# Attention heads: the next head's front put between the current head's softmax steps, with doubled per-head buffers, one projection bank and bf16 masks

## The chip, the cores and the metric

The kernel runs on the 8 cores of one Trainium2 chip. Every core runs the same program on its own 1,024 of the 8,192 tokens, and the cores exchange nothing. The metric is the device time of the slowest core in microseconds (us). A core has five engines: TensorE (PE) multiplies matrices, VectorE (DVE) and ScalarE (ACT) work element by element, GpSimd (POOL) and SyncE (SP) serve here to issue DMAs.

## What is computed

One transformer layer on x of shape (2, 4096, 2048): an attention block and a feed-forward block, each between two layernorms and with a residual.

```python
def attn(hidden):                         # 16 heads of 128, window 128, blocks of 16 tokens
    q  = rope(rmsnorm(hidden @ Wq + bq))             # per head
    ck, cv = keys, values of 256 entries, one per 16 tokens     # shared by the heads
    cs = where(cmask, q @ ck.T * scale, -1e9)
    sink_s = q @ sink_k[h] * scale
    a  = softmax(concat([cs, sink_s]))
    ctx_c = a[..., :C] @ cv + a[..., C:] * sink_v[h]
    lk = rope(rmsnorm(hidden @ Wlk + blk)); lv = hidden @ Wlv + blv   # per head
    ctx_l = softmax(where(lmask, q @ lk.T * scale, -1e9)) @ lv  # the last 128 tokens
    return (0.5 * (ctx_c + ctx_l)) @ Wo + bo
def ffn(x):
    gate, up = split(x @ ternary_quant(w_gate_up).T)
    return rms_norm(silu(gate) * up) @ ternary_quant(w_proj).T
x = x + layernorm(attn(layernorm(x)))
x = x + layernorm(ffn(layernorm(x)))
```

## The kernel before

The program is written as one list of instructions per engine. `Sched.op` and `Sched.dma` append to an engine's list, with the semaphore values to wait for; the waits stand ahead of the instruction in the same list. So the order of the work on each engine is the order in which the Python code emits it. DMAs stand in the lists of the engines that issue them: the weight slabs (`aslab`) on SP, the transposing loads of the quantization (`wt`) on ACT, its stores (`whatw`) on POOL. A `Bank` is one PSUM bank with its writer and readers: `wr_waits` gives what a new writer has to wait for.

The stages follow each other: casts of the weights to bf16 by DMA, layernorm and compressed entries of all 4,096 tokens of a batch, layernorm of the core's own 1,152 tokens, the loop over 16 heads, the output projection, the feed-forward block, the last layernorm.

The ternary quantization of the feed-forward weights runs beside the stages before the feed-forward block: 384 tiles of 128x1024, emitted by `pump_quant(n)`. For each tile `emit_qA` issues the transposing DMA (line 350), takes absolute values on DVE (L354), and computes group means and their broadcast through PE and ACT, twice (L362, L366, L370, L375). `emit_qB` of the tile before does the rest on DVE (L391 to L401). The last 48 tiles fall into the loop over the heads.

In that loop a head has a front and eight softmax steps, one for each chunk of 128 tokens.

- The front: `emit_proj` for q (two blocks of 512 columns, 16 matmuls each, L702, evacuated by ACT in L710); `emit_rms_rope` on q (square on ACT L719, sums on PE L726 and DVE L731, Sqrt on ACT L736, reciprocal on DVE L739, broadcast on PE L744 and DVE L748, scaling L752, the rotation L758 to L775); the same two for lk (blocks of 512, 512 and 128 columns); `emit_proj` for lv; nine transposes of lv (L797, L801); the sink scores (L807 to L836).
- The steps: `emit_scores(cch)` writes the scores of a chunk to bkSC or bkMS (L843, L847). `emit_chain(cch, P)` does the softmax: masks (L861, L864), maximum (L868, L871), Exp on ACT (L874, L877, L880), sums and reciprocal (L883, L886), scaling on ACT (L888, L891), transposes on PE (L901, L906) and their copies (L910, L912), the products with the values (L918 to L930), and the merge (ACT L934, DVE L938).

The scores of chunk k+1 are emitted ahead of the step of chunk k. `pump_quant(6)` follows every second chunk. The front of head h+1 is emitted behind the last step of head h. A projection's blocks go to bkA0 and bkA1 by turns; the rope uses bkMS and bkTF, as the quantization does.

Of the kernel before, what the change touches and what calls it, by code (L numbers as in the profile page):

```python
# [8 lines left out]
F32 = mybir.dt.float32  # L9
# [122 lines left out]
def build_program():  # L132
# [3 lines left out]
    def ext(name, shape, dtype=F32):  # L136
        return nc.dram_tensor(name, list(shape), dtype, kind="ExternalInput").ap()
# [5 lines left out]
    cmv = ext("cm", [NCH, 128, C]); lmv = ext("lm", [2, 128, 256])  # L143
# [80 lines left out]
    sb_cmask = sba("sb_cmask", [128, NCH, C], F32)  # L224
    sb_lmask = sba("sb_lmask", [128, 2, 256], F32)
# [33 lines left out]
    sb_lkr = sba("sb_lkr", [128, TEXT], BF16, at=a); a += TEXT * 2  # L259
    sb_lv = sba("sb_lv", [128, TEXT], BF16, at=a); a += TEXT * 2  # L260
    sb_lvT = sba("sb_lvT", [128, 9, 128], BF16, at=a); a += 9 * 128 * 2
    sb_qr = sba("sb_qr", [128, TOK], BF16, at=a); a += TOK * 2
# [7 lines left out]
    sb_evf = sba("sb_evf", [128, 512], F32)  # L270
    sb_sc = sba("sb_sc", [128, 2, 512], F32)
    sb_esc = sba("sb_esc", [128, 2, 512], F32)
# [4 lines left out]
    sb_snk = sba("sb_snk", [128, 20], F32)  # L277
# [409 lines left out]
    def emit_proj(Wsrc, cast_tok, h, bias_col, c0, ncol, out_f32, deps, out_bf=None):  # L687
        slab = next_slab()
        t_sl = Sc.dma("aslab", lambda e, slab=slab: e.dma_start(
            out=sb_wsl[:, slab, :, :],  # L690
            in_=Wsrc[:, h * 128:(h + 1) * 128].rearrange("(k p) n -> p k n", p=128)),
            waits=slab_cons[slab] + [cast_tok])
        slab_cons[slab] = []
        ev_toks = []
        for nb in range((ncol + 511) // 512):
            f0 = nb * 512
            cw = min(512, ncol - f0)
            bank = bkA0 if nb % 2 == 0 else bkA1
            w0 = bank.wr_waits() + [t_sl] + deps
            last = None  # L700
            for kd in range(16):
                last = Sc.op("tensor", lambda e, kd=kd, f0=f0, cw=cw, slab=slab, b=bank: e.matmul(  # L702
                    b.t[:, 0:cw], sb_wsl[:, slab, kd, :],
                    sb_xnT[:, kd, c0 + f0:c0 + f0 + cw],
                    start=(kd == 0), stop=(kd == 15)),
                    waits=w0 if kd == 0 else [], sig=(kd == 15))
            bank.set_writer(last)
            slab_cons[slab].append(last)
            dst = out_f32 if out_bf is None else out_bf
            tev = Sc.op("scalar", lambda e, f0=f0, cw=cw, dst=dst, b=bank: e.activation(  # L710
                dst[:, f0:f0 + cw], b.t[:, 0:cw], AF.Identity, bias=bias_col),
                waits=bank.rd_waits())
            bank.add_reader(tev)
            ev_toks.append(tev)
        return ev_toks
# [63 lines left out]
    prev_qr_cons, prev_lkr_cons, prev_lv_cons = [], [], []  # L779
    last_cmm3 = [None]  # L780
    for h in range(NH):
        q_ev = emit_proj(wbf_q, qcast_a["q"], h, sb_bqT[:, h:h + 1], 128, TOK,
                         sb_qf, BAR1 if h == 0 else [])
        qr_toks = emit_rms_rope(TOK, 128, sb_cols[:, 3:4], sb_qr,
                                q_ev + prev_qr_cons)
        prev_qr_cons = []
        lk_ev = emit_proj(wbf_lk, qcast_a["lk"], h, sb_blkT[:, h:h + 1], 0, TEXT,
                          sb_qf, qr_toks)
        lkr_toks = emit_rms_rope(TEXT, 0, sb_cols[:, 4:5], sb_lkr,
                                 lk_ev + prev_lkr_cons)  # L790
        prev_lkr_cons = []
        lv_ev = emit_proj(wbf_lv, qcast_a["lv"], h, sb_blvT[:, h:h + 1], 0, TEXT,
                          None, lkr_toks + prev_lv_cons, out_bf=sb_lv)
        prev_lv_cons = []
        lvT_toks = []
        for j in range(9):
# [4 lines left out]
            te = Sc.op("vector", lambda e, j=j: e.tensor_copy(  # L801
                sb_lvT[:, j, :], bkTB.t[:, 0:128]), waits=bkTB.rd_waits())
            bkTB.add_reader(te)
            lvT_toks.append(te)
            prev_lv_cons.append(tm)

        t_sr0 = Sc.op("tensor", lambda e, h=h: e.matmul(  # L807
            bkMS.t[0:1, 0:512], sb_sinkT[:, h:h + 1], sb_qr[:, 0:512],
# [4 lines left out]
            waits=bkMS.rd_waits())  # L813
        bkMS.add_reader(t_se0)
        t_sr1 = Sc.op("tensor", lambda e, h=h: e.matmul(
            bkMS.t[0:1, 0:512], sb_sinkT[:, h:h + 1], sb_qr[:, 512:1024],
# [7 lines left out]
            sb_u[0:1, 0:TOK], sb_row[0:1, 0:TOK]), waits=[t_se0, t_se1] + lkr_toks)  # L824
        snk_evs = []
        for cch in range(NCH):
# [5 lines left out]
            tev = Sc.op("vector", lambda e, cch=cch: e.tensor_copy(  # L832
                sb_snk[:, cch:cch + 1], bkTB.t[:, 896:897]), waits=bkTB.rd_waits())
            bkTB.add_reader(tev)
            snk_evs.append(tev)
        t_nsk = Sc.op("vector", lambda e: e.tensor_scalar(  # L836
            sb_snk[:, 8:16], sb_snk[:, 0:8], -1.0, None, ALU.mult), waits=snk_evs)

        def emit_scores(cch):
            q0 = cch * 128  # L840
            par = cch % 2
            P = bkSC if par == 0 else bkMS
            mm1 = Sc.op("tensor", lambda e, q0=q0, b=P: e.matmul(  # L843
                b.t[:, 0:256], sb_qr[:, q0:q0 + 128], sb_ckr[:],
                start=True, stop=False),
                waits=P.wr_waits() + qr_toks + ckcv_toks + lkr_toks, sig=False)
            mm2 = Sc.op("tensor", lambda e, q0=q0, b=P: e.matmul(  # L847
                b.t[:, 256:512], sb_qr[:, q0:q0 + 128], sb_lkr[:, q0:q0 + 256],
                start=False, stop=True), waits=[])
            P.set_writer(mm2)  # L850
            prev_qr_cons.append(mm2)
            prev_lkr_cons.append(mm2)
            return P

        def emit_chain(cch, P):
# [15 lines left out]
            t_mf = Sc.op("vector", lambda e, cch=cch, stc=stc: e.tensor_scalar(  # L871
                stc[:, 0:1], stc[:, 0:1], sb_snk[:, 8 + cch:9 + cch], None, ALU.min),
                waits=[t_mx, t_nsk])
# [6 lines left out]
            t_es = Sc.op("scalar", lambda e, cch=cch, par=par, stc=stc: e.activation(  # L880
                sb_snk[:, 16 + par:17 + par], sb_snk[:, cch:cch + 1], AF.Exp,
                bias=stc[:, 0:1]), waits=[t_mf] + esg[par])
            t_sa = Sc.op("vector", lambda e, par=par, stc=stc: e.tensor_tensor(  # L883
                stc[:, 2:3], stc[:, 2:3], sb_snk[:, 16 + par:17 + par], ALU.add),
# [9 lines left out]
            t_ak = Sc.op("vector", lambda e, par=par, stc=stc: e.scalar_tensor_tensor(  # L894
                sb_ask[:, par:par + 1], sb_snk[:, 16 + par:17 + par], 1.0,
                stc[:, 4:5], ALU.mult, ALU.mult), waits=[t_rc] + askg[par])
            esg[par] = [t_sa]
            tts = []
            tt = None
            for r in range(4):  # L900
# [26 lines left out]
            l1 = Sc.op("tensor", lambda e, par=par, cch=cch, b=X: e.matmul(  # L927
                b.t[:, 128:256], sb_lvT[:, cch, :], sb_attT[:, par, 256:384],
                start=False, stop=False), waits=lvT_toks, sig=False)
            l2 = Sc.op("tensor", lambda e, par=par, cch=cch, b=X: e.matmul(  # L930
                b.t[:, 128:256], sb_lvT[:, cch + 1, :], sb_attT[:, par, 384:512],
                start=False, stop=True), waits=[])
            X.set_writer(l2)
            t_m1 = Sc.op("scalar", lambda e, par=par, b=X: e.activation(  # L934
# [12 lines left out]
        chain_g = [[], []]  # L947
        esg = [[], []]
        att_g = [[], []]
        askg = [[], []]  # L950
        mtg = [[], []]
        pend = []
        for cch in range(NCH + 1):
# [5 lines left out]
            if cch % 2 == 0:  # L959
                pump_quant(6)  # L960
# [231 lines left out]
def _host_inputs(inputs, core):  # L1192
# [18 lines left out]
    for cch in range(NCH):  # L1211
# [11 lines left out]
        "cktcc": cktcc_, "cktns": cktns_, "cm": cmask, "lm": lmask,  # L1223
# [36 lines left out]
```

## Time and profile before

| | |
|---|---|
| time, median of 2 runs | 11,060.0 us (11,055.4 to 11,064.7) |
| the profiled execution | 11,091.9 us, span of its slowest core (core 3) 11,090.3 us |
| other cores' spans | 10,995.4 to 11,072.2 us |
| PE, DVE, ACT busy over the span | 35%, 28%, 17% |
| the loop over the heads | about 4,763 to 7,957 us of the span |
| TensorE's mean granted clock on the cores | 0.765 to 0.781 |

The profile is one execution on the slowest core. Busy time is the time in which an engine executes; register, branch, semaphore and DMA-issuing instructions aren't counted. A line of a timeline gives the start in us, the duration in us, engine, source line, operation, the tile written <- the tiles read, shapes, a count, and in brackets how long the engine was idle before it and on what it waited. The granted clock is the share of TensorE's full speed.

### The profile page before, as it was taken

What the parts mean: (1) busy time and instruction counts of PE and PEld (TensorE: products, weight loads), DVE (VectorE), ACT (ScalarE), POOL (GpSimd) and SP (SyncE); (2) the same over time, 40 slices, a digit from 0 to 9 for tenths busy, and PEclk for the clock granted to TensorE, in tenths of its full rate; (3) what the DMA queues carried; (4) which work ended last, traced back from release to release, by engine and by line L of the source; (5) the groups of instructions that cost most, each with busy time, mean ns of one, the idle gap of its engine ahead of it and who ended that gap; (6) DMA issues with size and microseconds to landing.
All of it is one profiled execution on the core that took longest, in us unless ns stands there. A gap on an engine that the chain in (4) does not pass through costs nothing.

```text
span 11090.3 us, 62098 instructions; the slowest of 8 cores (10995.4 to 11090.3 us)
## 1 busy us (share of the span) xinstructions
PE 3918.2 (35%) x13190; PEld 1330.1 (12%) x13190; DVE 3130.5 (28%) x7044; ACT 1894.9 (17%) x3387; POOL 265.0 (2%) x409
## 2 busy tenths in 40 slices
PE   0000022222222222233333343433333387569853
PEld 0000000000000000000011111111111133223321
DVE  0000244444444444433333333333201300000002
ACT  0000232232323222222212112121100100000000
POOL 0000000000000000000000000000000000000000
PEclk9999999999999965555555555555566688788776
DMA  9999722222222222211100000000011344234423
GB/s 100 111 109 108 103 66 63 69 63 68 63 67 63 59 63 65 61 39 38 38 10 10 8 10 10 10 10 6 11 28 53 106 114 108 77 89 114 101 77 126
DMA packets 1226709, 692.15 MB, mean 62 GB/s; under 512 B 1085805, under 2 KB 1185526, under 8 KB 1210358
## 3 DMA queue, kind: packets, MB, share of 16 engines
q0 software_dynamic: 39776, 236.85, 13.8%
q10 hardware_dynamic: 1000448, 302.06, 11.9%
q1 hardware_dynamic: 186134, 149.28, 4.6%
q8 instruction: 133, 2.18, 0.1%
q14 instruction: 218, 1.79, 0.1%
HBM read 587.24 MB, written 270.53 MB: 77 GB/s over the span
## 4 chain that ended last, share of the span: by engine, by line
PE 27%; DMA 23%; DVE 15%; ACT 12%; another core or an unknown queue 11%; issue 9%; ACTq 1%; DVEq 1%; SPq 0%; POOL 0%; POOLq 0%
DMA sb_wt<-wbf_gu 8%; DMA sb_wsl<-whatT_gu 5%; PE pbA L1126 5%; PE pbA L1080 5%; PE pbA L702 4%; DMA sb_wt<-wbf_p 4%; ACT sb_shs L366 4%; PE ptrf L370 4%; DMA ffnsc<-sb_mtmp 3%; DVE sb_row L739 2%; PE pmisc L362 2%; ACT sb_shf L375 2%; PE pbA L980 2%; DMA aosc<-sb_mtmp 1%
## 5 line engine op out<-in xcount | busy, mean ns | idle before, releaser
L362 PE MATMUL pmisc<-sb_absq,sb_I 128*2 128x512 bf16 x768 | 449.8, 586 | 1908.9 <-DVE sb_absq L354 1908.9
L366 ACT ACTIVATE sb_shs<-pmisc 2x512 bf16<-2x512 f32 x768 | 450.8, 587 | 1977.2 <-PE pmisc L362 1943.7
L370 PE MATMUL ptrf<-sb_shs,sb_E 2*128 2x512 bf16 x768 | 446.5, 581 | 638.7 <-ACT sb_shs L366 638.7
L1080 PE MATMUL pbA<-sb_xn2T,sb_wsl 128*128 128x512 bf16 x2048 | 529.1, 418 | 159.0 <-DMA sb_wsl<-whatT_gu 159.0
L354 DVE TENSOR_SCALAR sb_absq<-sb_wt 128x1024 uint16<-128x1024 uint16 x384 | 163.6, 426 | 1449.5 <-DMA sb_wt<-wbf_gu 933.8
L375 ACT ACTIVATE sb_shf<-ptrf 128x512 bf16<-128x512 f32 x768 | 458.8, 597 | 652.7 <-PE ptrf L370 648.3
L401 DVE SCALAR_TENSOR_TENSOR sb_what<-sb_mq,sb_ssq 128x512 bf16<-128x512 bf16 x768 | 531.8, 692 | 109.8 <-DVE sb_ssq L397 69.7
L1126 PE MATMUL pbA<-sb_hh,sb_wsl 128*128 128x512 bf16 x2048 | 552.3, 441 | 20.1 <-DMA sb_wsl<-whatT_p 17.8
L702 PE MATMUL pbA<-sb_xnT,sb_wsl 128*128 128x512 bf16 (+1 forms) x2048 | 490.5, 411 | 106.7 <-DVE sb_qr L775 54.1
L1090 PE MATMUL pbB<-sb_xn2T,sb_wsl 128*128 128x512 bf16 x2048 | 515.1, 410 | 0.0
L512 PE MATMUL pmisc<-sb_stat,sb_patt 128*8 128x1 f32 x64 | 6.0, 163 | 1437.1 <-ACT sb_stat L509 1437.1
L433 DVE TENSOR_REDUCE sb_stat<-sb_xc 128x1 f32<-128x2048 f32 x41 | 93.3, 2276 | 1264.8 <-DMA sb_xc<-xb 1258.5
L1100 DVE TENSOR_TENSOR sb_hh<-pbB,sb_evf 128x512 bf16<-128x512 f32 x128 | 88.5, 691 | 1094.1 <-PE pbB L1090 1094.1
L397 DVE TENSOR_TENSOR sb_ssq<-sb_sgq,sb_shf 128x512 uint16<-128x512 uint16 x768 | 326.6, 425 | 83.5 <-DVE sb_sgq L394 3.2
L901 PE MATMUL ptrb<-sb_idbf,sb_attbf 128*128 128x128 bf16 x512 | 95.0, 288 | 719.3 <-ACT sb_attbf L888 689.7
L391 DVE TENSOR_TENSOR sb_mq<-sb_absq,sb_shf 128x512 bf16<-128x512 bf16 x768 | 323.7, 422 | 41.7 <-DVE sb_what L401 1.8
L362 PEld LDWEIGHTS pmisc<-sb_absq,sb_I 128*2 128x2 bf16 x768 | 60.7, 79 | 2247.7 <-issue 2247.7
L744 PE MATMUL ptrf<-sb_row,sb_onesr 1*128 1x512 f32 (+1 forms) x160 | 142.7, 993 | 359.9 <-DVE sb_row L739 309.4
L1097 ACT ACTIVATE sb_evf<-pbA 128x512 f32<-128x512 f32 x128 | 76.4, 597 | 1098.4 <-PE pbA L1080 1098.3
L1080 PEld LDWEIGHTS pbA<-sb_xn2T,sb_wsl 128*128 128x128 bf16 x2048 | 205.9, 104 | 481.5 <-issue 392.4
L1126 PEld LDWEIGHTS pbA<-sb_hh,sb_wsl 128*128 128x128 bf16 x2048 | 222.9, 110 | 339.1 <-issue 232.5
L702 PEld LDWEIGHTS pbA<-sb_xnT,sb_wsl 128*128 128x128 bf16 x2048 | 210.3, 113 | 386.1 <-issue 304.5
(188 smaller groups left out, 4541.0 us busy)
## 6 DMA issues: line engine op xcount, KB each, us to landing
sb_wsl<-whatT_gu ACTq DMA_DIRECT2D x256, 512.0 KB, 5.8
wbf_gu<-Wgu POOLq DMA_DIRECT2D x4, 16384.0 KB, 313.4
whatT_gu<-sb_what POOLq DMA_DIRECT2D x256, 256.0 KB, 3.2
wbf_p<-Wp POOLq DMA_DIRECT2D x4, 8192.0 KB, 272.2
sb_xc<-xb SPq DMA_DIRECT2D x32, 1024.0 KB, 5.1
whatT_p<-sb_what POOLq DMA_DIRECT2D x128, 256.0 KB, 4.2
sb_xc<-xo SPq DMA_DIRECT2D x17, 1024.0 KB, 6.8
wbf_q<-Wq POOLq DMA_DIRECT2D x1, 8192.0 KB, 230.6
```

Of the source, the lines that this page charges most:

```text
L362: tm = Sc.op("tensor", lambda e, fs=fs, sl=sl: e.matmul(bkMS.t[0:2, 0:512], sb_I2[:], sb_absq[:, sl, fs:fs + 512], start=True, stop=True), ...
L366: tse = Sc.op("scalar", lambda e, ssl=ssl: e.activation(sb_shs[:, ssl, :], bkMS.t[0:2, 0:512], AF.Identity), waits=bkMS.rd_waits() + gsrin ...
L370: tex = Sc.op("tensor", lambda e, ssl=ssl: e.matmul(bkTF.t[:, 0:512], sb_E2[:], sb_shs[:, ssl, :], start=True, stop=True), waits=bkTF.wr_w ...
L375: tshf = Sc.op("scalar", lambda e, ssl=ssl: e.activation(sb_shf[:, ssl, :], bkTF.t[:, 0:512], AF.Identity), waits=bkTF.rd_waits() + shf_co ...
L391: tmq = Sc.op("vector", lambda e, fs=fs, sl=sl, ssl=ssl: e.tensor_tensor(sb_mq[:, 0, :], sb_absq[:, sl, fs:fs + 512], sb_shf[:, ssl, :], A ...
L397: tss = Sc.op("vector", lambda e, q2=q2, ssl=ssl: e.tensor_tensor(sb_ssq[:, 0, :], sb_sgq[:, 0, :], sb_shf[:, ssl, :].bitcast(U16), ALU.bi ...
L401: twh = Sc.op("vector", lambda e, fs=fs, w3=w3, q2=q2: e.scalar_tensor_tensor(sb_what[:, w3, fs:fs + 512], sb_mq[:, 0, :], 2.0, sb_ssq[:, ...
L702: last = Sc.op("tensor", lambda e, kd=kd, f0=f0, cw=cw, slab=slab, b=bank: e.matmul(b.t[:, 0:cw], sb_wsl[:, slab, kd, :], sb_xnT[:, kd, c0 ...
L739: t_rc2 = Sc.op("vector", lambda e: e.reciprocal(sb_row[0:1, 0:ncol], sb_row[0:1, 0:ncol]), waits=[t_sd])
L1080: lastg = Sc.op("tensor", lambda e, kd=kd, sl=sl, hoff=hoff, b=bg: e.matmul(b.t[:, 0:512], sb_wsl[:, sl * 2, kd, :], sb_xn2T[:, kd, hoff:h ...
L1090: lastu = Sc.op("tensor", lambda e, kd=kd, sl=sl, hoff=hoff, b=bu: e.matmul(b.t[:, 0:512], sb_wsl[:, sl * 2 + 1, kd, :], sb_xn2T[:, kd, ho ...
L1126: last = Sc.op("tensor", lambda e, kd=kd, wsrc=wsrc, b=bank: e.matmul(b.t[:, 0:512], wsrc, h_tile(kd), start=(kd == 0), stop=(kd == 63)), ...
```

## The change

The front becomes a generator, `front_gen(h)`, that stops after each of its seven parts: q projection, q rope, lk projection, lk rope, lv projection, transposes of lv, sink. Head 0's front is emitted whole before the loop. Then, in head h, each of the nine rounds emits the scores of chunk cch, the step of chunk cch-1, one part of the front of head h+1, and two quantization tiles. Tiles that a front writes and the steps read (sb_qr2, sb_lkr2, sb_lvT2, sb_snk) have two copies. All blocks of a projection go to bkA0; the odd chunks' scores move from bkMS to bkA1. To make room in SBUF, the masks and sb_esc become bf16 (the host sends bf16 masks), and sb_evf shares its place with sb_sc.

```diff
-    cmv = ext("cm", [NCH, 128, C]); lmv = ext("lm", [2, 128, 256])
+    cmv = ext("cm", [NCH, 128, C], BF16); lmv = ext("lm", [2, 128, 256], BF16)
...
-    sb_cmask = sba("sb_cmask", [128, NCH, C], F32)
-    sb_lmask = sba("sb_lmask", [128, 2, 256], F32)
+    sb_cmask = sba("sb_cmask", [128, NCH, C], BF16)
+    sb_lmask = sba("sb_lmask", [128, 2, 256], BF16)
...
+    sb_qr2 = sba("sb_qr2", [128, 2, TOK], BF16, at=a); a += 2 * TOK * 2
...
+    sb_evf = sba("sb_evf", [128, 512], F32, at=sc_at)
+    sb_esc = sba("sb_esc", [128, 2, 512], BF16)
...
+    sb_snk = sba("sb_snk", [128, 2, 20], F32)
+    sb_lkr2 = sba("sb_lkr2", [128, 2, TEXT], BF16)
+    sb_lvT2 = sba("sb_lvT2", [128, 2, 9, 128], BF16)
...
-            bank = bkA0 if nb % 2 == 0 else bkA1
+            bank = bank_fixed or (bkA0 if nb % 2 == 0 else bkA1)
...
-    for h in range(NH):
+    def front_gen(h):
+        hs = h % 2
...
         q_ev = emit_proj(wbf_q, qcast_a["q"], h, sb_bqT[:, h:h + 1], 128, TOK,
-                         sb_qf, BAR1 if h == 0 else [])
+                         sb_qf, deps0, bank_fixed=bkA0)
+        yield
+        qr_toks = emit_rms_rope(TOK, 128, sb_cols[:, 3:4], sb_qr2[:, hs, :], q_ev)
+        yield
         lk_ev = emit_proj(wbf_lk, qcast_a["lk"], h, sb_blkT[:, h:h + 1], 0, TEXT,
-                          sb_qf, qr_toks)
+                          sb_qf, qr_toks + prev_lkr_cons[hs], bank_fixed=bkA0)
+        prev_lkr_cons[hs] = []
+        yield
+        lkr_toks = emit_rms_rope(TEXT, 0, sb_cols[:, 4:5], sb_lkr2[:, hs, :], lk_ev)
+        yield
         lv_ev = emit_proj(wbf_lv, qcast_a["lv"], h, sb_blvT[:, h:h + 1], 0, TEXT,
-                          None, lkr_toks + prev_lv_cons, out_bf=sb_lv)
+                          None, lkr_toks + prev_lv_cons[hs], out_bf=sb_lv,
+                          bank_fixed=bkA0)
+        yield
...
+        front_state[hs] = {"qr": qr_toks, "lkr": lkr_toks, "lvT": lvT_toks,
+                           "nsk": [t_nsk], "qf_free": lkr_toks}
+        yield
...
+    for h in range(NH):
+        hs = h % 2
+        fs = front_state[hs]
...
+        gen_next = front_gen(h + 1) if h + 1 < NH else None
...
-            P = bkSC if par == 0 else bkMS
+            P = bkSC if par == 0 else bkA1
...
         for cch in range(NCH + 1):
             if cch < NCH:
                 pend.append((cch, emit_scores(cch)))
             if len(pend) > (1 if cch < NCH else 0):
                 c0_, P0_ = pend.pop(0)
                 emit_chain(c0_, P0_)
-            if cch % 2 == 0:
-                pump_quant(6)
+            gen_next = run_gen(gen_next)
+            pump_quant(2)
+        while gen_next is not None:
+            gen_next = run_gen(gen_next)
```

## Rows read from the trace of the kernel before

**Rows 1.** The page, part 1: busy us (share of the span) and instructions of each engine.
```profile
PE 3918.2 (35%) x13190; PEld 1330.1 (12%) x13190; DVE 3130.5 (28%) x7044; ACT 1894.9 (17%) x3387; POOL 265.0 (2%) x409
```

**Rows 2.** Busy time by stretch: us; then each engine's busy us, granted clock, DMA.
```profile
4763.00:7957.00 3194.00, 1178.43 (x4400) 430.81 (x4400) 1142.21 (x2483) 655.57 (x1439) 42.68 (x49) 0.56 0.07 16
...
7364.60:7538.60 174.00, 67.72 (x264) 26.25 (x263) 59.69 (x128) 34.19 (x78) 0.00 (x0) 0.56 0.04 9
```

**Rows 3.** Waits in 4763 to 7957: who waited for whom: total us, times, longest.
```profile
PE ptrb L901 <- ACT sb_attbf L888: 689.7, 128, 6.4
...
ACT sb_qf L710 <- PE pbA L702: 596.2, 80, 26.5
...
PE ptrf L744 <- DVE sb_row L739: 309.4, 32, 10.1
```

**Rows 4.** Timeline (start, us, engine, line, tiles, idle before): between two steps.
```profile
6006.23 0.29 DVE L938 SCALAR_TENSOR_TENSOR sb_merged<-pbB,sb_mtmp 128x128 bf16<-128x128 f32 x1 [1.50 <-ACT sb_mtmp L934]
...
6008.59 0.51 ACT L874 ACTIVATE sb_esc<-sb_sc,sb_stat 128x256 f32<-128x256 f32 x1 [2.46 <-DVE sb_stat L871]
```

**Rows 5.** Timeline: the table load before the first Exp of a head.
```profile
7366.68 1.28 ACT L874 ACT_TABLE_LOAD   x1 [18.80 <-DVE sb_stat L871]
...
7367.97 0.51 ACT L874 ACTIVATE sb_esc<-sb_sc,sb_stat 128x256 f32<-128x256 f32 x1
```

**Rows 6.** Timeline: one head, its steps' end and the next head's front.
```profile
7364.41 0.17 DVE L836 TENSOR_SCALAR sb_snk<-sb_snk 128x8 f32<-128x8 f32 x1 [0.43 <-DVE sb_snk L832]
...
7432.61 9.04 PE L702 MATMUL pbA<-sb_xnT,sb_wsl 128*128 128x512 bf16 x32
...
7433.39 0.29 DVE L938 SCALAR_TENSOR_TENSOR sb_merged<-pbB,sb_mtmp 128x128 bf16<-128x128 f32 x1 [1.50 <-ACT sb_mtmp L934]
...
7458.80 2.04 PE L744 MATMUL ptrf<-sb_row,sb_onesr 1*128 1x512 f32 x2 [1.05 <-DVE sb_rsqb L748]
...
7468.24 0.42 DVE L775 COPY sb_qr<-sb_qs 64x1024 bf16<-64x1024 bf16 x1
...
7468.81 11.38 PE L702 MATMUL pbA<-sb_xnT,sb_wsl 128*128 128x512 bf16 x48 [3.38 <-DVE sb_qr L775]
...
7520.62 0.69 ACT L710 ACTIVATE sb_lv<-pbA,sb_blvT 128x512 bf16<-128x512 f32 x1 [3.51 <-PE pbA L702]
...
7538.57 0.17 DVE L836 TENSOR_SCALAR sb_snk<-sb_snk 128x8 f32<-128x8 f32 x1 [0.43 <-DVE sb_snk L832]
```

**Rows 7.** Timeline: the first head's quantization tiles between its steps.
```profile
4864.18 0.42 PE L847 MATMUL psc<-sb_lkr,sb_qr 128*128 128x256 bf16 x1
...
4864.75 0.17 DVE L836 TENSOR_SCALAR sb_snk<-sb_snk 128x8 f32<-128x8 f32 x1 [0.43 <-DVE sb_snk L832]
...
4866.85 0.58 PE L370 MATMUL ptrf<-sb_shs,sb_E 2*128 2x512 bf16 x1 [0.83 <-ACT sb_shs L366]
...
4869.74 1.16 ACTq L350 DMA_TRANSPOSE sb_wt<-wbf_p  x1
...
4874.03 0.43 DVE L354 TENSOR_SCALAR sb_absq<-sb_wt 128x1024 uint16<-128x1024 uint16 x1 [4.74 <-DMA sb_wt<-wbf_p]
...
4910.20 0.43 DVE L354 TENSOR_SCALAR sb_absq<-sb_wt 128x1024 uint16<-128x1024 uint16 x1 [4.67 <-DMA sb_wt<-wbf_p]
...
4914.54 0.42 DVE L861 SCALAR_TENSOR_TENSOR sb_sc<-psc,sb_cmask 128x256 f32<-128x256 f32 x1
...
4935.16 0.43 DVE L354 TENSOR_SCALAR sb_absq<-sb_wt 128x1024 uint16<-128x1024 uint16 x1 [2.40 <-DMA sb_wt<-wbf_p]
...
5200.36 8.65 PE L702 MATMUL pbA<-sb_xnT,sb_wsl 128*128 128x512 bf16 x32
```

**Rows 8.** Timeline: a head's q projection and its two evacuations.
```profile
6737.43 9.82 PE L702 MATMUL pbA<-sb_xnT,sb_wsl 128*128 128x512 bf16 x32
...
6743.89 0.69 ACT L710 ACTIVATE sb_qf<-pbA,sb_bqT 128x512 f32<-128x512 f32 x1 [5.79 <-PE pbA L702]
...
6747.34 0.69 ACT L710 ACTIVATE sb_qf<-pbA,sb_bqT 128x512 f32<-128x512 f32 x1 [2.77 <-PE pbA L702]
```

## What the change was predicted to do

> **What bounds the kernel now.** I read four views of the profile: the page, then the busy time by stretch, the waits, and last the timeline of single heads. The page shows that no engine is near its limit over the span: PE is busy 35% [rows 1]. So the time lies in stages, and the change touches one of them, the loop over the 16 heads. It lasts 3,194 us, with PE busy 1,178 us, DVE 1,142 us and ACT 656 us [rows 2]. One head without quantization takes 174.2 us, from one L836 to the next, and PE is busy 67.7 us of it, DVE 59.7 us, ACT 34.2 us [rows 2, 6]. The reader is to see a stage in which the engines take turns. The waits say who waits for whom: PE stood 689.7 us before the transposes of L901 for ACT's normalisation, and ACT 596.2 us at L710 for the projections [rows 3]. The timeline gives the two halves of a head: eight softmax steps that take 68.2 us (L836 at 7364.41 to the next projection at 7432.61), and a front of 106.0 us (7432.61 to the next L836) [rows 6]. Without one table load of 1.28 us [rows 5] that is some 8.4 us a step.
>
> Each engine takes its list in the order in which it was written. The scores that L861 reads were in PSUM at about 4864.6, and L861 ran on DVE at 4914.54, behind six quantization tiles [rows 7]. Work that could run, but stands behind something that waits, waits too. This decides the case.
>
> **The order after.** For chunk k the lists hold, on every engine: scores k, softmax step k-1, one part of the next head's front, two quantization tiles. The parts are q projection, q rope, lk projection, lk rope, lv projection, lv transposes, sink; they fall after steps none, 0, 1, 2, 3, 4, 5. I call a step Ck. What can run beside what?
>
> Rope parts, transposes and sink hold DVE work in front of the next step's first DVE instruction, and that step's ACT, PE and DVE work is one chain. So nothing of a step runs beside them: the ropes stay on the path whole, with their reciprocals, before which PE waits 9.7 us on average (309.4 us in 32 times) [rows 3].
>
> Projection parts hold no DVE work. The step behind such a part can do its opening on DVE (mask, maximum, minimum with the sink) while PE multiplies. But its first Exp stands on ACT behind the projection's last evacuation (L710). So just the opening is hidden: from the end of L938 at 6006.52 to Exp at 6008.59 it is 2.07 us; Exp will start some 0.1 us after the evacuation, which leaves 1.97 us for each of three projections, 5.9 us a head [rows 4].
>
> Hand-offs: now a projection for lk or lv starts 0.15 us after the last rope copy (7468.24 + 0.42 to 7468.81). After, it follows the last matmul of the step before, as the q projection does now, which starts at 7432.61, 1.07 us before that step's L938 ends (7433.39 + 0.29). That saves 1.22 us twice, 2.4 us. A rope's first ACT instruction follows L934 and not L938, at least the 0.29 us of L938 earlier, twice: 0.6 us [rows 6].
>
> **What it adds: one PSUM bank.** The blocks of a projection alternated between two banks; now bkA0 takes all, since bkA1 holds scores. Each block after the first waits until ACT has read the one before: five times a head (1 + 2 + 2). This wait doesn't occur in L702 now. The nearest rows: PE stood 0.83 us round ACT's reading of 512 columns of one bank before L370 [rows 7], and 1.05 us round DVE's reading of ptrf before L744 [rows 6]. ACT's L710 takes 0.69 us [rows 8]. I take the middle, 0.94 us: 4.7 us a head; ends 4.2 and 5.3. Behind the waiting matmul stand the rest of its projection and the next scores on PE, and ACT's Exp waits for the last block, so all of it counts.
>
> **What it adds: table loads.** A head loads two tables now, one for Sqrt and one for Exp. After, Sqrt comes back for the lk rope, between C2's Exp and C3's: four loads in a head, two more. A load lies on the path: 1.28 us at 7366.68, and Exp starts 0.01 us after it [rows 5]. Two more cost 2.6 us. The Trainium skill speaks against the change here: "ScalarE: Activation LUTs", section "What ACT_TABLE_LOAD costs", puts a switch at 2.66 us, a drain counted in, and asks that functions be batched by set. By it the 15 heads would cost 41 us more, 11,041 us in all; the trace shows no drain behind the load.
>
> **Edits at nothing.** Scores move from bkMS to bkA1: both are free by the time. The masks and sb_esc become bf16: the evacuation L710 takes 0.69 us whether it writes f32 (6747.34) or bf16 (7520.62), so I count nothing for a type [rows 6, 8]. The doubled buffers only permit the order. The weight slabs are fetched four items ahead in both orders, and the trace shows PE waiting at 7432.61 for none [rows 6]; should one come late, a projection would wait. SP issues them in the same order as now. The tiles' stores on POOL spread over a head more; the last comes in head 2 in place of head 1, and the feed-forward block that reads them begins after the 16th.
>
> **The sum for a head:** +4.7 +2.6 -5.9 -2.4 -0.6 = -1.6 us. Fifteen heads have a next one: -24 us. The first front still runs alone, with its five bank waits: +4.7 us.
>
> **Quantization.** 48 of 384 tiles lie in this stage. Now they come in sixes between steps; after in twos behind each of the first 24 parts or steps. A tile costs 8.9 us now: the first head's steps take 335.6 us (4864.75 to 5200.36), 68.2 us of them the steps' own, and hold 30 tiles; 48 cost 428 us [rows 6, 7]. Each tile waits for its transposing DMA, which stands on ACT's queue behind the ACT work of the tile before; from issue (4869.74) to L354 (4874.03) it is 4.29 us. The pitch in a run is 9.04 us (4874.03 to 4910.20, four tiles), and the last tile holds DVE 4.34 us (to 4914.54). So two tiles cost: behind rope, transposes or sink, where ACT has long been free and the DMA lands early, 9.04 + 4.34 = 13.4 us; behind a bare step 2.40 us more (the wait at 4935.16), 15.8 us; behind a projection 4.29 + 13.4, and the opening of the step is no longer hidden, + 1.97: 19.6 us [rows 7]. A head with nine such pairs: 3 x 19.6 + 4 x 13.4 + 2 x 15.8 = 144 us. The 48 tiles: 2 x 144 + 3 x 19.6 + 3 x 13.4 = 387 us, 41 us less. Ends: every pair at 19.6 us (470 us, +83 against my value) or at 13.4 us (322 us, -65).
>
> **Total:** -24 + 5 - 41 = -60 us. The profiled execution took 11,091.9 us (span 11,090.3 and 1.6 around it); it becomes 11,032 us. The median of the runs, 11,060 us, is 0.29% below that execution, so I forecast 11,000 us. With the ends of the bank wait (9 us either way) and of the tiles the likeliest case spans 10,925 to 11,095 us.
>
> **Rivals.** *The front hides behind the steps.* This is what two heads side by side suggest: engines idle two thirds of a head [rows 2]. If all 68.2 us of steps ran under the 106.0 us of front, 15 heads would give 1,020 us: near 10,000 us; were only the three projections hidden, some 10 us each (6.46 and 3.45 us for two blocks [rows 8]), 450 us: near 10,550 us. Against it stands the fixed order on each engine [rows 7]. Chance 0.05.
>
> *The clock stays down in the projections*, the rival on the other side. A projection starts at the lower level: the first 512 columns took 6.46 us (6737.43 to 6743.89) and the second block 3.45 us (6743.89 to 6747.34) [rows 8]; the granted clock of the whole head is 0.56, nearly the lower of the two levels, 1.2 and 2.4 GHz [rows 2]. The new pause after each block could delay the rise. If all later blocks (1 + 1.25 + 1.25) went at the pace of that first one, a head would lose 3.5 x 3.0 = 10.5 us, 169 us over 16 heads: 11,169 us. It decides once it takes over 60/16 = 3.8 us of a head. For it: first blocks do run slow. Against it: the pause is about 0.94 us, and PE has worked through a whole block by then. The Trainium skill's page "TensorE: Matmul & The Clock Gate", section "A second HAM failure mode: psum-queue depth-cycling", tells of such short idles between groups as a cause of a clock that goes up and down; no run here shows it yet. Chance 0.12.
>
> *The clock stays up*, as projections, steps and tiles follow more closely. First blocks at the pace of second ones give 3 x 3.0 us, and the broadcasts of L744 (2.04 us [rows 6], four of 512 columns a head) half of 8.2 us: 13.1 us a head, 197 us: 10,800 us. Against it: PE still idles through each reciprocal [rows 3]. Chance 0.06.
>
> *No effect at all from the reordering*, with quantization unchanged: 11,041 us, inside the forecast's span.
>
> **Chances.** Forecast 0.77. Over 2% faster means under 10,839 us, about what a measurement of this kernel can tell from no change: the first rival and most of the third, 0.10. Over 2% slower means above 11,281 us, which no case reaches; for what I haven't seen 0.04. Within 2%: 0.86. The range takes in the forecast's span and nearly all of the slow-clock case, 10,900 to 11,160 us.
>
> **What would show it.** Right: a head of about 172 us without tiles; L702's later blocks 0.9 us apart in PE's idle time, released by ACT; about 61 table loads in this stage; a reciprocal with no softmax instruction beside it; Exp right behind the third L710. Wrong: Exp or the L901 transposes running inside a projection, a granted clock in this stage far from 0.56, or second blocks over 5 us.

## The result, and the profile after

The changed kernel takes 11,111.6 us (median of 35 runs, 11,090.3 to 11,179.8) where the kernel before takes 11,084.0 us (34 runs): a ratio of 1.0034, with a 95% interval from 1.0018 to 1.0050. It is a little slower. I had forecast 60 us less.

The profiled execution of after took 11,156.5 us, with a span of 11,154.8 us on core 6, the slowest. The page, part 1 (engine, busy us, share of the span, instructions), answers [rows 1]:

```profile
PE 3880.0 (35%) x13190; PEld 1308.8 (12%) x13190; DVE 3128.2 (28%) x7044; ACT 1930.3 (17%) x3417; POOL 265.0 (2%) x409
```

The work is the same; ACT has 30 instructions more. I cut the span into stages, from the first and last rows of three lines on every core: the loop over the heads (first matmul of a head's projection to the first of the output projection), the output projection, and the feed-forward block (first matmul of its gate product to the last of its last product). Means over the eight cores, us:

| kernel | heads | output projection | feed-forward |
|---|---|---|---|
| before | 3,203.5 | 809.7 | 2,145.8 |
| after | 3,140.3 | 813.6 | 2,286.4 |
| difference | -63 | +4 | +141 |

So the forecast gain is there, where it was forecast. It is lost again later, in a block that the diff doesn't touch. The three differences give +82 us on the mean core; the two profiled executions are 65 us apart, the medians 28 us, the fastest runs 67 us (11,090.3 and 11,023.6). In some executions of any of these kernels the cores of one die show a lower granted clock than the others and run longer, as cores 0 to 3 of before (0.765 to 0.767 over the run) and 4 to 7 of after (0.773 to 0.777) do in these two profiles. On the other four cores of each, at 0.779 to 0.781, the block takes 2,129 us before and 2,264 us after, +136, and the heads 3,199 and 3,140 us, -59: the two readings stand without that difference.

**The heads.** Busy time by stretch of after, for the loop and for one head (the columns are those of [rows 2]):

```profile
4710.00:7850.00 3140.00, 1157.70 (x4401) 412.25 (x4402) 1143.01 (x2488) 686.65 (x1469) 43.87 (x50) 0.58 0.07 16
7413.87:7584.13 170.26, 65.65 (x263) 24.77 (x263) 59.81 (x129) 36.18 (x80) 0.00 (x0) 0.59 0.03 7
```

The head takes 170.3 us instead of 174.0, and the granted clock is 0.58 to 0.59 instead of 0.56 [rows 2]; over the loop it is 0.576 to 0.579 on the eight cores, where before has 0.562 to 0.572. The waits of after (who waited for whom: total us, times, longest), beside [rows 3]:

```profile
PE ptrb L957 <- ACT sb_attbf L944: 664.9, 128, 9.1
...
ACT sb_qf L712 <- PE pbA L704: 352.1, 80, 26.5
...
PE ptrf L746 <- DVE sb_row L741: 329.6, 32, 11.0
```

The wait for the softmax (L957, which was L901) has gone from 689.7 us to 664.9 us only: the front now stands between the steps, but the softmax still runs with PE idle. The timeline of after, same head (start, us, engine, line, tiles, idle before), beside [rows 6]:

```profile
7413.87 0.17 DVE L858 TENSOR_SCALAR sb_snk<-sb_snk 128x8 f32<-128x8 f32 x1 [0.43 <-DVE sb_snk L852]
...
7430.26 4.51 PE L704 MATMUL pbA<-sb_xnT,sb_wsl 128*128 128x512 bf16 x16
...
7435.81 3.61 PE L704 MATMUL pbA<-sb_xnT,sb_wsl 128*128 128x512 bf16 x16 [1.04 <-ACT sb_qf L712]
...
7439.52 0.69 ACT L712 ACTIVATE sb_qf<-pbA,sb_bqT 128x512 f32<-128x512 f32 x1 [3.97 <-PE pbA L704]
...
7440.11 0.50 ACT L930 ACTIVATE sb_esc<-sb_sc,sb_stat 128x256 bf16<-128x256 f32 x1
...
7450.24 1.28 ACT L738 ACT_TABLE_LOAD   x1 [3.22 <-DVE sb_row L733]
...
7474.58 1.28 ACT L930 ACT_TABLE_LOAD   x1 [21.91 <-DVE sb_stat L927]
7475.88 0.51 ACT L930 ACTIVATE sb_esc<-sb_sc,sb_stat 128x256 bf16<-128x256 f32 x1
...
7481.18 6.34 PE L704 MATMUL pbA<-sb_xnT,sb_wsl 128*128 128x512 bf16 x16
...
7493.22 1.05 PE L704 MATMUL pbA<-sb_xnT,sb_wsl 128*128 128x128 bf16 x16 [1.04 <-ACT sb_qf L712]
...
7505.78 1.28 ACT L738 ACT_TABLE_LOAD   x1 [4.13 <-DVE sb_row L733]
...
7508.43 7.34 DVE L741 RECIPROCAL sb_row<-sb_row 1x1152 f32<-1x1152 f32 x1 [2.73 <-ACT sb_row L738]
...
7533.76 1.28 ACT L930 ACT_TABLE_LOAD   x1 [25.43 <-DVE sb_stat L927]
```

The reader is to see the forecast order at work: a block, a pause of 1.04 us while ACT empties the one bank, the next block; Exp (L930) right behind the last evacuation, so that a step's opening is hidden but nothing else of it; four table loads, two for Sqrt (L738) and two for Exp; a reciprocal with nothing beside it.

**The feed-forward block.** Busy time by stretch over this block, on core 5 of before and core 1 of after, each one of the four at 0.779 to 0.781 (us; busy us and instructions of PE, PEld, which is TensorE's loading of weights, DVE, ACT, POOL; granted clock; DMA share; GB/s). Before, then after:

```profile
8762.00:10903.00 2141.00, 1480.67 (x6268) 625.92 (x6268) 137.87 (x283) 102.83 (x224) 0.00 (x0) 0.88 0.40 98
```

```profile
8698.00:10957.00 2259.00, 1519.44 (x6268) 634.87 (x6266) 137.86 (x283) 103.11 (x225) 0.00 (x0) 0.86 0.44 93
```

The waits of PE in the same stretches. Before, then after:

```profile
PE ptrb L1142 <- DMA ffnsc<-sb_mtmp: 379.0, 93, 6.6
...
PE pbA L1080 <- DMA sb_wsl<-whatT_gu: 222.6, 127, 7.1
```

```profile
PE ptrb L1196 <- DMA ffnsc<-sb_mtmp: 410.5, 93, 7.7
...
PE pbA L1134 <- DMA sb_wsl<-whatT_gu: 266.7, 127, 7.1
```

The matmuls of the gate product (count, then busy us and mean ns, then idle us before them). Before, then after:

```profile
L1080 PE MATMUL pbA<-sb_xn2T,sb_wsl 128*128 128x512 bf16 x2048 | 497.9, 399 | 222.6 <-DMA sb_wsl<-whatT_gu 222.6
```

```profile
L1134 PE MATMUL pbA<-sb_xn2T,sb_wsl 128*128 128x512 bf16 x2048 | 536.9, 422 | 266.7 <-DMA sb_wsl<-whatT_gu 266.7
```

The same bytes take a larger share of the DMA engines and arrive at 93 instead of 98 GB/s. PE waits 44 us more for weight slabs and 31 us more for the stores of the results, and the same matmuls take 39 us more, at a granted clock of 0.86 instead of 0.88. These three are 114 us of the 118 us between the two stretches. All 39 us lie in the gate product, whose blocks stand behind the waits for slabs; the up product keeps its 462.9 us and the last product its 509 to 510 us.

The queue itself, in 200 us of the gate product on core 5, 9000 to 9200 us (queue, kind: packets, MB, share of 16 engines). Before, then after:

```profile
q10 hardware_dynamic: 92793, 23.57, 51.2%
```

```profile
q10 hardware_dynamic: 84604, 21.49, 52.1%
```

These packets are 256 bytes each. Share x 200 us x 16 engines / packets is 17.7 ns of engine time for one packet before and 19.7 ns after. Whether the source in HBM has moved these rows don't say; the second run below, which leaves it alone, rules it out as the cause. What has moved is the destination: the tile sb_wsl, which holds the four weight slabs, started at byte 187,136 of each partition and starts at 187,200 now. The allocator rounds to 64 bytes. In the diff all changed tiles ahead of sb_wsl cancel (-4,096 and -1,024 for the masks, -2,048 for sb_evf, -2,048 for sb_esc, +4,608 and +4,608 for the doubled sb_lkr2 and sb_lvT2) except sb_snk: 80 bytes become 160, which rounds to 64 more. 187,136 is a multiple of 256; 187,200 is not.

### The profile page after: what moved, and what is told of

It reads as the page before. It is cut to its first block, busy times and chain, and to the rows that moved or that the text cites. A ratio compares the mean times of both kernels' runs of the same rounds, so it can differ in the third digit from the quotient of the medians.

```text
span 11154.8 us, 61857 instructions; the slowest of 8 cores (11074.2 to 11154.8 us)
## 1 busy us (share of the span) xinstructions
PE 3880.0 (35%) x13190; PEld 1308.8 (12%) x13190; DVE 3128.2 (28%) x7044; ACT 1930.3 (17%) x3417; POOL 265.0 (2%) x409
## 4 chain that ended last, share of the span: by engine, by line
PE 27%; DMA 24%; DVE 14%; ACT 12%; another core or an unknown queue 11%; issue 10%; ACTq 1%; DVEq 1%; SPq 0%; POOL 0%; POOLq 0%
DMA sb_wt<-wbf_gu 8%; DMA sb_wsl<-whatT_gu 6%; PE pbA L1134 5%; PE pbA L1180 5%; PE pbA L704 4%; DMA sb_wt<-wbf_p 4%; ACT sb_shs L367 4%; PE ptrf L371 4%; DMA ffnsc<-sb_mtmp 3%; DVE sb_row L741 2%; PE pmisc L363 2%; PE pbA L1034 2%; ACT sb_shf L376 2%; DMA aosc<-sb_mtmp 1%
## 5 line engine op out<-in xcount | busy, mean ns | idle before, releaser
L1134 PE MATMUL pbA<-sb_xn2T,sb_wsl 128*128 128x512 bf16 x2048 | 561.3, 437 | 276.8 <-DMA sb_wsl<-whatT_gu 276.8
L402 DVE SCALAR_TENSOR_TENSOR sb_what<-sb_mq,sb_ssq 128x512 bf16<-128x512 bf16 x768 | 531.5, 692 | 109.4 <-DVE sb_ssq L398 69.0
L704 PE MATMUL pbA<-sb_xnT,sb_wsl 128*128 128x512 bf16 (+1 forms) x2048 | 468.4, 390 | 91.5 <-ACT sb_qf L712 50.1
L1144 PE MATMUL pbB<-sb_xn2T,sb_wsl 128*128 128x512 bf16 x2048 | 462.9, 379 | 2.9 <-DMA sb_wsl<-whatT_gu 2.6
L957 PE MATMUL ptrb<-sb_idbf,sb_attbf 128*128 128x128 bf16 x512 | 94.5, 287 | 694.8 <-ACT sb_attbf L944 664.9
L741 DVE RECIPROCAL sb_row<-sb_row 1x1024 f32<-1x1024 f32 (+1 forms) x32 | 222.1, 6941 | 83.7 <-ACT sb_row L738 83.7
```

The lines of the kernel that those rows point to most:

```text
L402: twh = Sc.op("vector", lambda e, fs=fs, w3=w3, q2=q2: e.scalar_tensor_tensor(sb_what[:, w3, fs:fs + 512], sb_mq[:, 0, :], 2.0, sb_ssq[:, ...
L741: t_rc2 = Sc.op("vector", lambda e: e.reciprocal(sb_row[0:1, 0:ncol], sb_row[0:1, 0:ncol]), waits=[t_sd])
L1134: lastg = Sc.op("tensor", lambda e, kd=kd, sl=sl, hoff=hoff, b=bg: e.matmul(b.t[:, 0:512], sb_wsl[:, sl * 2, kd, :], sb_xn2T[:, kd, hoff:h ...
L1144: lastu = Sc.op("tensor", lambda e, kd=kd, sl=sl, hoff=hoff, b=bu: e.matmul(b.t[:, 0:512], sb_wsl[:, sl * 2 + 1, kd, :], sb_xn2T[:, kd, ho ...
```

## The experiments

Eight kernels were run in two sets of four, each set on one chip, timed against before. Before took 11,028.8 us in the first set and 11,094.3 us in the second.

**First set: is it the address?** The theory at this point was that the address costs the time, with two rivals: other timing of the cores, or another change of layout.

after, with the slabs moved to 187,264 (128 past a multiple of 256):

```
+    cur[0] = (cur[0] + 127) // 128 * 128
     sb_wsl = sba("sb_wsl", [128, 4, 16, 128], BF16)
```

> The changed kernel with sb_wsl and the tiles behind it moved up by 64 bytes, to 187,264, a multiple of 128, as it was before the change (187,136); nothing else differs. In the traces the head loop won 61 us, as forecast, and the feed-forward block lost some 140 us, with less moved for the same busy time of the DMA engines (106 to 110 GB/s where it was 112 to 118). Theory A (the change moved the slabs to an address that is an odd multiple of 64, and 256-byte pieces land slower there): the feed-forward block comes back to its length before, and the kernel is 60 us faster than before, ratio 0.994 to 0.995. Theory B (the cores enter the block closer together and compete for HBM): the block stays long, ratio 1.003. Theory C (the smaller bf16 masks moved the tensors in HBM): the same, 1.003.

Measured: 11,090.2 us, ratio 1.0053 (1.0034 to 1.0071); heads 3,137.0 us, feed-forward 2,294.7 us. The theory in its first form, that 128 bytes suffice, fell: nothing came back.

before, with 64 bytes left free ahead of the slabs:

```
+    cur[0] = cur[0] + 64
     sb_wsl = sba("sb_wsl", [128, 4, 16, 128], BF16)
```

> The kernel before with sb_wsl and the tiles behind it moved up by 64 bytes, to 187,200, an odd multiple of 64, where the change puts them; nothing else differs. Theory A: the feed-forward block gets 100 us or more longer while the head loop keeps its 3,200 us; ratio 1.009 to 1.012. Theories B and C: no difference, ratio 1.000.

Measured: 11,150.7 us, ratio 1.0109 (1.0082 to 1.0136); heads 3,194.1 us, feed-forward 2,298.7 us, 153 us more than before. One line that moves a tile by 64 bytes, in a kernel that is otherwise the one before, makes the whole loss. Behind sb_wsl the line moves only the tiles of the quantization, which is over when the feed-forward block begins. So both rivals fell: order and masks are those of before here, and if the cores' timing changed, only that address can have changed it.

after, with the projections' blocks on two banks by turns, as they were before (bkB0 in place of bkA1, which holds scores now):

```
-            bank = bank_fixed or (bkA0 if nb % 2 == 0 else bkA1)
+            bank = bkA0 if nb % 2 == 0 else bkB0
```

> The changed kernel with the blocks of a projection on bkA0 and bkB0 by turns in place of bkA0 alone; the slabs stay where the change put them. If the wait for the one bank costs what the sum said (five waits of 0.94 us a head), the head loop gets 75 us shorter, 3,065 us in place of 3,140, and the ratio to the kernel before falls from 1.003 to 0.997. If the waits are hidden, or the clock takes back what they give, no change.

Measured: 10,993.4 us, ratio 0.9971 (0.9958 to 0.9984); heads 3,049.4 us, 91 us less than after; feed-forward 2,286.1 us, unchanged. The pauses of L704 are the reason: in after PE waited in all (us, times)

```profile
  ACT sb_qf L712: 50.1, 48
  ACT sb_lv L712: 33.5, 32
```

which is 83.6 us, 1.045 us each; in this run the line's list has no ACT in it. So the wait for the one bank costs at least what the sum said; the heads gained more than the 75 us expected and than the pauses' 83.6 us, and where the rest comes from was not looked for.

before, with two quantization tiles behind every step instead of six behind every second:

```
-            if cch % 2 == 0:
-                pump_quant(6)
+            pump_quant(2)
```

(The odd chunks' scores go to bkA1, so that they don't share bkMS with the tiles.)

> The kernel before with two quantization tiles behind each of the nine rounds of a head in place of six behind every second one, and with the odd chunks' scores on bkA1, which this order needs. The fronts stay behind the steps. By the sum's prices a pair behind a bare step costs 15.8 us, so the 48 tiles cost 379 us in place of 428: 40 to 50 us less, ratio 0.996. If spreading them wins nothing of itself, ratio 1.000.

Measured: 10,986.4 us, ratio 0.9966 (0.9951 to 0.9981); heads 3,161.5 us, 42 us less than before. Later heads keep their length: 171.2 to 174.3 us. The spreading of the tiles alone brings what the forecast gave it.

**Second set: 256 bytes, and what the order could have brought.** The address theory was now: the slabs must start at a multiple of 256.

after, with sb_ask (4 bytes a partition, 64 with rounding) allocated behind sb_what instead of ahead of the slabs, so that sb_wsl is at 187,136 again:

```
-    sb_ask = sba("sb_ask", [128, 2], BF16)
     sb_ckf = sba("sb_ckf", [128, C], F32, at=r2)
...
     sb_what = sba("sb_what", [128, 3, 1024], BF16)
+    sb_ask = sba("sb_ask", [128, 2], BF16)
```

> The kernel after, with the tile sb_ask (4 bytes a partition) allocated behind sb_what instead of ahead of sb_wsl, so that sb_wsl starts at byte 187,136 of each partition, as in the kernel before (a multiple of 256). Nothing else is changed. Theory A' (the four slabs must start at a multiple of 256 bytes, since the feed-forward block's transfers write them in pieces of 256): feed-forward block back to 2,125 to 2,150 us from 2,286, packets of queue q10 back to about 17.7 ns from 19.7 to 20.3, whole kernel 10,945 to 10,965 us on a chip where before takes 11,029, ratio 0.992 to 0.995. Rival B (the changed heads put the cores in another step at the feed-forward block, so they collide in HBM): feed-forward block stays at about 2,286, ratio 1.003. Rival C (the bf16 masks or another tile moved): 1.003 too.

Measured: 10,993.1 us, ratio 0.9899 (0.9867 to 0.9931); heads 3,139.8 us, feed-forward 2,138.6 us, 148 us less than after. The ratio is better than I expected; the stages are as expected, and give -73 us against before, near the 69 us between the fastest runs (10,977.2 and 11,046.0). So the ratio says more than the edit brings. Core 5 in the feed-forward block, by stretch, and then its queue from 9000 to 9200 us:

```profile
8697.00:10823.00 2126.00, 1485.81 (x6266) 626.11 (x6266) 137.96 (x283) 102.96 (x224) 0.00 (x0) 0.87 0.40 99
```

```profile
q10 hardware_dynamic: 90031, 22.87, 49.6%
```

17.6 ns a packet, 99 GB/s, clock 0.87, matmuls 1,485.8 us: all four are within 1% or so of those of before on this core. With two runs in opposite directions the cause is settled: the address of sb_wsl.

before, with 128 bytes left free ahead of the slabs:

```
+    cur[0] = cur[0] + 128
     sb_wsl = sba("sb_wsl", [128, 4, 16, 128], BF16)
```

> The kernel before, with 128 bytes left free ahead of sb_wsl (start 187,264, 128 over a multiple of 256). Theory A' (any start that is not a multiple of 256 makes each 256-byte piece straddle a boundary): feed-forward block about 2,295 us against 2,146, 20 ns a packet, ratio 1.009 to 1.013, as with 64 bytes. Rival A (only odd multiples of 64 cost something): 1.000. Rival B: 1.000.

Measured: 11,175.1 us, ratio 1.0070 (1.0046 to 1.0094); feed-forward 2,263.0 us, 117 us more than before. So 128 hurts in the kernel before too. The block came out 32 us below what I expected, and the ratio below its range; whether 128 costs a little less than 64 these runs don't decide, as in after the two are alike. All runs together, for the gate product on core 5 (9000 to 9200 us, and 9900 to 10100 us in the second figure):

| kernel | start of sb_wsl past a multiple of 256 | ns a packet |
|---|---|---|
| before | 0 | 17.7, 17.6 |
| after | 64 | 19.7, 20.3 |
| after, slabs at 128 | 128 | 20.0, 20.0 |
| before, 64 free | 64 | 20.0, 19.2 |
| after, sb_ask moved | 0 | 17.6, 17.6 |
| before, 128 free | 128 | 19.3, 19.1 |

after with aligned slabs and finer interleaving: the generator that holds the next head's front yields ahead of each block of 16 matmuls, and the step asks for one block between its softmax and its transposes:

```
+        for nb in range((ncol + 511) // 512):
+            yield "blk"
...
             esg[par] = [t_sa]
+            if nxt is not None:
+                nxt.run("blk")
             tt = None
             for r in range(4):
...
-            gen_next = run_gen(gen_next)
+            while nxt is not None and nxt.run("post"):
+                pass
             pump_quant(2)
```

("post" stands for the ropes, the transposes and the sink.)

> The kernel after on aligned slabs (as the run with sb_ask moved), with the next head's eight projection blocks of 16 matmuls issued one at a time, each in a step of this head between its softmax and its transposes, the ropes and transposes of the front at the ends of the steps, and the column tiles of the quantization two a round. So a block (3.6 to 4.5 us of TensorE) stands where TensorE waited for the softmax. Theory I (the front was only moved as whole projections, so that it stood ahead of a round's transposes instead of behind the softmax; a block per step is hidden): about 30 us less for a head, 15 heads, heads about 2,690 us, whole kernel 10,500 to 10,600 us, ratio 0.952 to 0.961. Rival II (the ropes between the steps hold DVE and ACT and set the round anyway, so the blocks find no idle time): heads 3,100 to 3,200, ratio 0.990 to 1.000.

Measured: 10,555.9 us, ratio 0.9515 (0.9480 to 0.9549). It beats both kernels by some 5%. Heads 2,684.5 us on the mean core, and a head without tiles 141.6 us. Busy time by stretch over its loop on core 3:

```profile
4722.00:7402.00 2680.00, 1151.04 (x4400) 440.77 (x4400) 1145.94 (x2488) 679.89 (x1469) 43.85 (x50) 0.61 0.08 19
```

PE, DVE and ACT are busy as long as in after; 460 us of idle time is gone. The timeline of one step shows which (same columns as above):

```profile
7233.56 0.27 PE L932 MATMUL psc<-sb_lkr,sb_qr 128*128 128x256 bf16 x1
...
7233.66 3.62 PE L736 MATMUL pbA<-sb_xnT,sb_wsl 128*128 128x512 bf16 x16
...
7234.18 0.29 DVE L1026 SCALAR_TENSOR_TENSOR sb_merged<-pbB,sb_mtmp 128x128 bf16<-128x128 f32 x1 [1.24 <-ACT sb_mtmp L1022]
...
7239.24 0.51 ACT L976 ACTIVATE sb_attbf<-sb_esc,sb_stat 128x256 bf16<-128x256 bf16 x1
7239.26 0.13 PEld L988 LDWEIGHTS ptrb<-sb_idbf,sb_attbf 128*128 128x128 bf16 x2 [2.48 <-issue]
7239.29 0.27 PE L988 MATMUL ptrb<-sb_idbf,sb_attbf 128*128 128x128 bf16 x2 [2.01 <-ACT sb_attbf L973]
...
7239.65 0.67 ACT L744 ACTIVATE sb_qf<-pbA,sb_blkT 128x512 f32<-128x512 f32 x1
...
7242.31 0.29 DVE L1026 SCALAR_TENSOR_TENSOR sb_merged<-pbB,sb_mtmp 128x128 bf16<-128x128 f32 x1 [1.35 <-ACT sb_mtmp L1022]
```

A block of 3.62 us runs while DVE and ACT do the softmax, and PE still waits 2.01 us for ACT before the transposes. From one L1026 to the next it is 8.13 us with a projection block inside; a bare step takes some 8.4 us.

after with aligned slabs and two banks, the third and the fifth run's edits together:

> The run with sb_ask moved (aligned slabs) and, besides, the front's projection blocks on two banks by turns (bkA0, bkB0) in place of bkA0 alone. If the two edits add (the alignment acts in the feed-forward block, the banks in the heads): heads about 3,049 us, feed-forward about 2,135, whole kernel about 10,850 to 10,870 us, ratio 0.984 to 0.987. If the alignment is worth nothing: 0.997, as two banks alone gave.

Measured: 10,945.2 us, the median of six runs; the ratio, 0.9849 (0.9810 to 0.9887), leaves out the longest of them. Heads 3,049.2 us, feed-forward 2,164.2 us. The two edits add: one acts in the heads alone, the other in the feed-forward block alone. That block is 26 us longer than with sb_ask moved alone; it is longer on cores 2, 3, 6 and 7. Packets take 17.7 ns there too. On cores 6 and 7 the matmuls run at a granted clock of 0.82, where cores 0, 1, 4 and 5 have 0.87 to 0.88; why isn't shown, and cores 2 and 3 (0.85 to 0.86) aren't explained by the clock alone.

## Why the prediction was wrong

**The step that failed is "Edits at nothing".** It went through the edits to buffers and asked of each type and each doubling what it costs where the buffer is used. It did not ask what the sum of the new sizes does to the address of the next tile. The part that should have stood there: the tiles that lie behind the edited ones, and who reads and writes them. That is sb_wsl, and its largest user is the feed-forward block, whose transfers keep the DMA engines 40% busy before and PE waiting 222.6 us for slabs. The term is +141 us in the profiles; the fifth run takes 148 us off the block of after, and the second puts 153 us into that of before. No rival of mine contained it, since all of them played inside the heads. That 11,111.6 us lies inside the range of 10,900 to 11,160 us is luck: its upper end was put there for the clock that stays down, which didn't happen.

**The sum for the heads came out right, with errors in its terms that cancel.** Forecast -60 us, measured -63 us on the mean core. By its own steps, from the intervals between the rows of L836 and L858 on the slowest cores:

| step | forecast | measured |
|---|---|---|
| a bank wait | 0.94 us | 1.045 us (83.6 us in 80 times) |
| table loads in the loop | about 61 | 61 (31 for Exp, 30 for Sqrt), 1.283 us each |
| a head without tiles | -1.6 us | -3.8 us (169.7 us over 12 heads, 173.5 us over 13) |
| the first front | +4.7 us | +7.7 us (109.4 us against 101.8) |
| the 48 tiles | 387 us, -41 | 407 us, -13 (420 us before, by the same method) |
| sum | -24 + 5 - 41 = -60 us | -57 + 8 - 13 = -62 us |

The 407 us are the first three intervals, 899.1 us, less two heads of 169.7 us and one of 152.9 us, which lacks two steps of 8.4 us. *The head* gained 2.2 us more than forecast; the matmuls of its three projections give 2.0 us: over the last 12 heads they take 29.0 us a head instead of 31.0 us, pauses left out, on the slowest cores. In the head shown the first blocks take 4.51 us, 6.34 us and 5.77 us (at 7540.36); that of [rows 8] took 6.46 us up to its evacuation. I had called a faster first block a rival of 197 us; a small share of it happened inside the likeliest case. *The tiles* in pairs cost 17.0 us a pair instead of 16.1. Behind bare steps they cost what was forecast (15.8 us a pair is 379 us; the fourth run's 42 us less gives 378 us), so the error lies with the pairs behind ropes, transposes and projections; it was not taken apart.

**Table loads.** The trace of after has 30 more loads of 1.283 us, 38 us in all, and Exp starts 0.02 us after one (7474.58 + 1.28 to 7475.88). The Trainium skill's rule, "ScalarE: Activation LUTs", section "What ACT_TABLE_LOAD costs", had a drain counted in, 2.66 us a switch; no drain shows here either, so the row's price held.

**The rivals.** *The front hides behind the steps* did not happen in the change: L957 keeps its 664.9 us. But it was no idle thought. "Were only the three projections hidden", the prediction said, near 10,550 us; the seventh run hides just these, and takes 10,555.9 us; as a ratio to before, 0.954 was said and 0.9515 measured, and the heads got 519 us shorter, where the forecast and this rival together made 510 us. What stood against it, the fixed order on each engine, can be rewritten: a whole projection ahead of a step's transposes delays the softmax, one block behind the softmax doesn't. *The clock stays down in the projections* fell: second blocks take 3.61 us right after a pause of 1.04 us, and the granted clock of the loop rose a little. *The clock stays up* fell too, but for the 2.0 us a head above. *No effect at all from the reordering* has a wrong number: 11,041 us is the sum without the tiles' 41 us; no effect at all would be 11,060 us. Either case fell: tiles alone give 42 us in the fourth run, and after with aligned slabs has the heads at -64 us.

The points named as signs were right (a head of 169.7 us for some 172, 61 table loads, blocks 1.04 us apart for 0.9, a reciprocal alone, Exp behind the third L712). All lay in the loop over the heads; none would have shown the feed-forward block.

## What to carry to other kernels

A diff that changes the size of any tile moves every tile allocated behind it: compare the start addresses before and after, and look at the tiles that large transfers of small pieces write, however far from the edit they are used. Where an edit's own stage gains as forecast and the total doesn't, compare the lengths of all stages first. And when the next iteration's matmuls are to hide behind a chain of other engines, cut them into pieces no longer than the chain's gap, and place each at the gap: moved as a whole they only change places with what they were to hide behind.

## What the runs showed of the hardware that was not expected

A transfer in pieces of 256 bytes into SBUF costs 17.6 to 17.7 ns of DMA engine time a piece when the destination starts at a multiple of 256 bytes, and 19.1 to 20.3 ns when it starts 64 or 128 bytes past one: 8 to 15% more. The traces' records of single packets, over the whole feed-forward block, say where this comes from. In the table each range spans all eight cores of five kernels (sb_wsl at a multiple of 256: before and the fourth, fifth, seventh and eighth run; past one: after and the first, second, third and sixth run):

| packets | at a multiple of 256 | 64 or 128 past one |
|---|---|---|
| 256 bytes, slabs of the gate and up products: mean | 17.7 ns | 18.9 to 20.2 ns |
| of these, exactly 18 ns | 90 to 91% | 61 to 73% |
| of these, over 25 ns | under 0.1% | 6 to 16% |
| 1,024 bytes, slabs of the last product: mean | 54.9 to 58.7 ns | 73.8 to 76.5 ns |
| 512 bytes, stores of the results: mean | 27.3 to 27.4 ns | 33.8 to 34.7 ns |

So most of the 256-byte pieces cost what they cost before, and some take far longer. The larger pieces pay more, 26 to 39%. And the stores pay 23 to 27%, though the second and sixth run leave their tile (sb_mtmp) and their place in HBM alone: the slabs' transfers slow down others beside them.

The Trainium skill's page "DMA: Bandwidth & Descriptors", section "How a descriptor splits into AXI transactions", says that a transaction must start at a 256-byte boundary, and that a descriptor which doesn't start at one begins with a transaction from the boundary below, whose unused bytes cost beats as well. It speaks of reading; here the written side moved. The runs agree that such a start costs more. Estimates by the page's count of beats don't fit: a piece of 256 bytes would cost 10 for 8 at 64 and 12 for 8 at 128, and one of 1,024 bytes 34 for 32 and 36 for 32. The measured rise is smaller than that for the first and larger for the second, and 128 is not dearer than 64.

The second surprise is where the block's time went: not only into waits for slabs. Beside core 5 of before, core 1 of after has 44 us more of these, 31 us more waits for the stores and 39 us more in the gate product's matmuls. On cores with a granted clock of 0.777 or more over the run (4 to 7 of before and all of the fourth and fifth run; 0 to 3 of after and all of the sixth run) PE's waits for slabs are 223 to 247 us with sb_wsl at a multiple of 256 and 257 to 286 us past one, those for stores 334 to 379 us and 404 to 415 us, and, where no records are missing, the gate product's matmuls 491 to 511 us and 520 to 548 us. The last go with a lower granted clock behind longer waits; whether the waits themselves bring the clock down was not tried apart.
